# Two of every 54 edge tiles of the first layer fetched by TensorE with one-hot source columns over streamed node rows; the order flags by transposes

## The diff under test

In the first layer the iterations 1 to 84 are taken in 28 runs of three. In each run GpSimd leaves out the first two tiles of the last block (2 of 54). Their 256 source numbers are spread over all partitions (a diagonal by VectorE, a matmul with ones, a copy by ScalarE). All 49 tiles of 128 node rows of `x` are streamed in 17 groups of three from HBM, on ScalarE's DMA queue, through three buffers. For each group VectorE compares the source numbers with the node numbers of the group (one instruction, 128x768), and TensorE adds six float32 matmuls of 128x160 (one for each node tile and picked edge tile) into two banks; 98 matmuls make a run. ScalarE copies the two banks into the block buffer before the block's sums. The groups are placed one to a block. The loops of all engines are unrolled by three. Besides this, the flags' two measures are turned by TensorE transposes, not by a DMA through HBM; the weight table `fc1` of the second layer is spread later, straight from SBUF; `plain0` has one buffer in place of two.

```diff
+RUN = 3
+PICKED = 2
+GROUPS = [range(lo, min(lo + 3, NT)) for lo in range(0, NT, 3)]
...
-        def gather_block(pool, i, q, first, table, loaded, landed, freed):
+        def gather_block(pool, i, q, first, table, loaded, landed, freed, skipped=0):
...
-            for k in range(K):
+            for k in range(skipped, K):
...
+                    with pool.Fori(0, RUNS) as b:
+                        for n in range(RUN):
+                            for q in range(U):
+                                gather_block(pool, b * RUN + (n + 1), q, False, table, loaded, landed, freed,
+                                             PICKED if table is not y_dram and picking((n, b), q) else 0)
...
+                def load_group(b, g):
+
+                    if g >= 3:
+                        wait_apart(act, pick_done, picks_before(b, g - 2))
...
+                    act.dma_start(pick_rows[g % 3][:, 0:len(tiles), :], a["x"][tiles[0] * P:(tiles[-1] + 1) * P, :].rearrange("(r p) d -> p r d", p=P))\
+                       .then_inc(pick_loaded[g % 3], 16)
...
+                        if picking(pick, q):
+                            wait_apart(act, pick_done, picks_before(pick[1], len(GROUPS)))
+                            act.activation(gat[U - 1][:, 0:PICKED, :], pick_out, ACT.Copy).then_inc(pick_out_set, 1)
...
+                def pick_group(b, g):
+
+                    wait_apart(pe, pick_hot_set, b * len(GROUPS) + (g + 1))
+                    wait_apart(pe, pick_loaded[g % 3], b * (16 * PER_RUN[g % 3]) + (16 * (g // 3) + 16))
+                    for r, t in enumerate(GROUPS[g]):
+                        for k in range(PICKED):
+                            mm = pe.matmul(pick_out[:, k, :], pick_hot[g % 2][:, r, k * P:k * P + P], pick_rows[g % 3][:, r, :],
+                                           start=(t == 0), stop=(t == NT - 1))
+                    mm.then_inc(pick_done, 1)
...
+                        if picking(pick, q):
+                            wait_apart(pe, pick_out_set, pick[1] + 1)
                         block_sums(pe, 0, sum_bank(s), gat[q], hot[s]).then_inc(summed[0], 1)
...
+                        for g in groups_at(pick, q):
+                            pick_group(pick[1], g)
...
+                def pick_onehots(b, g):
...
+                    dve.tensor_tensor(pick_hot[g % 2][:, 0:n, :], pick_src.rearrange("p (o k) e -> p o (k e)", o=1).to_broadcast([P, n, PICKED * P]),
+                                      node_ids[:, tiles[0]:tiles[0] + n].rearrange("p (r o) -> p r o", o=1).to_broadcast([P, n, PICKED * P]),
+                                      ALU.is_equal).then_inc(pick_hot_set, 1)
```

More of the change, by code:

```diff
@@ L42 @@
 NE = ITERS - EARLY
+RUN = 3
+PICKED = 2
+GROUPS = [range(lo, min(lo + 3, NT)) for lo in range(0, NT, 3)]
+PICK_HALF = 2 * RUN - 1
 EPS = 1e-5
@@ L86, in build @@
         ROOM = 11248
+        KEPT = 10700
         work = sb("work", [P, ROOM])
@@ L117, in build @@
         rad = [carve(BE // 2, 6 * NB).bitcast(BF16) for _ in range(U)]
+        pick_rows = [work[:, shared0 + 480 + 480 * n:shared0 + 960 + 480 * n].rearrange("p (r d) -> p r d", d=D) for n in range(3)]
+        pick_hot = [work[:, prod0 + 768 * n:prod0 + 768 * n + 768].rearrange("p (r e) -> p r e", r=3) for n in range(2)]
+        pick_diag = work[:, prod0 + 1536:prod0 + 1792].rearrange("p (k e) -> p k e", k=PICKED)
+        pick_src = pick_diag
+        assert PICKED * P == 256 and prod0 + 1792 <= prod0 + 2 * K * ZW and used[0] == shared0 + 480 * 4
+        used[0] = KEPT
+        fc1_in, fc1_rest = carve(NR, NB), carve(NR, NB)
+        fc1_parts = carve(3 * NR // 2, NB).bitcast(BF16).rearrange("p (m n) -> p m n", m=3)
+        node_numbers, pick_idx, ones = carve(NT), carve(PICKED).bitcast(I32), carve(P)
         after_loop = [[], []]
@@ L140, in build @@
         banks = [psum_all[:, n, :] for n in range(8)]
-        plain0 = [banks[7][:, s * K * W:(s + 1) * K * W].rearrange("p (k n) -> p k n", k=K) for s in range(2)]
+        plain0 = banks[7][:, 0:K * W].rearrange("p (k n) -> p k n", k=K)
+        node_ids = banks[7][:, K * W:K * W + NT]
         iota0 = banks[7][:, 2 * K * W:2 * K * W + W]
+        pick_out = psum_all[:, 5:5 + PICKED, 0:D]
+        pick_spread = banks[6][:, 0:PICKED * P].rearrange("p (k e) -> p k e", k=PICKED)
         none0 = banks[7][0:RP, 2 * K * W + W:2 * K * W + W + 1].to_broadcast([RP, RN])
@@ L184, in load_flags, with iterations, chunks @@
             return [engine.value_load(flags[0:1, n:n + 1], min_val=0, max_val=1) for n in range(3)]
[L186 to L191, removed]
+        def iterations(engine, body, ending, found=None, before_flags=lambda: None, run=1):
+            def chunks(b, lo, tile):
+                for n in range(run):
+                    body(lo + n, False, False, None if tile is None else tile + n, (n, b) if run > 1 else None)
+            runs, late_runs = (EARLY - 1) // run, (ITERS - 1 - EARLY) // run
+            assert (EARLY - 1) % run == 0
+            body(0, True, False, None, None)
+            with engine.Fori(0, runs) as b:
+                chunks(b, b * run + 1, None)
             before_flags()
@@ L195, in iterations @@
             with engine.If(in_order):
[L196 to L199, removed]
+                chunks(runs, EARLY, 0)
+                with engine.Fori(0, late_runs - 1) as m:
+                    chunks(m + (runs + 1), m * run + (EARLY + run), m * run + run)
+                for i in range(EARLY + late_runs * run, ITERS):
+                    body(i, False, i == ITERS - 1, i - EARLY, None)
@@ L200, in iterations @@
                 ending()
             with engine.If(late):
-                with engine.Fori(EARLY, ITERS - 1) as i:
-                    body(i, False, False, None)
-                body(ITERS - 1, False, True, None)
-            return found
-        def refill_indices(sp, i, h, loaded, landed):
+                with engine.Fori(0, late_runs) as m:
+                    chunks(m + runs, m * run + EARLY, None)
+                for i in range(EARLY + late_runs * run, ITERS):
+                    body(i, False, i == ITERS - 1, None, None)
@@ new lines, in iterations, with picking, group_of, groups_at @@
+            return found
+        def picking(pick, q):
+            return pick is not None and pick[0] == RUN - 1 and q == U - 1
+        def group_of(pick, q):
+            g = None if pick is None else pick[0] * U + q - 1
+            return g if g is not None and 0 <= g < len(GROUPS) - 1 else None
+        def groups_at(pick, q):
+            g = group_of(pick, q)
+            return [] if g is None else [g, g + 1] if g == len(GROUPS) - 2 else [g]
+        def landed_by(i, s, pick):
+            if s < U - 1 or pick == ():
+                return i * (16 * K) + 16 * K
+            if pick is None:
+                return (i + 1) * 16 * K - i // RUN * 16 * PICKED
+            n, b = pick
+            return b * (16 * (RUN * K - PICKED)) + (16 * K * (n + 2) - 16 * PICKED * (n == RUN - 1))
@@ L640, in build @@
             sem(n) for n in ("mins_found", "bases_found", "margins_found", "diagonals_set", "bases_spread", "bases_set"))
-        rel_found, far_found, measures_stored, measures_loaded, extremes_found, flags_found, flags_set = (
-            sem(n) for n in ("rel_found", "far_found", "measures_stored", "measures_loaded", "extremes_found", "flags_found", "flags_set"))
+        rel_found, far_found, measures_turned, extremes_found, flags_found, flags_set = (
+            sem(n) for n in ("rel_found", "far_found", "measures_turned", "extremes_found", "flags_found", "flags_set"))
         sh_soon_loaded, sh_rest_loaded, rel_all_found = sem("sh_soon_loaded"), sem("sh_rest_loaded"), sem("rel_all_found")
@@ L653, in build, with picks_before @@
         rad_split, fc1_split = ([sem(f"{name}_split{m}") for m in range(4)] for name in ("rad", "fc1"))
-        rad_in_loaded, rad_stored, fc1_in_loaded, fc1_stored = (
-            sem(n) for n in ("rad_in_loaded", "rad_stored", "fc1_in_loaded", "fc1_stored"))
+        rad_in_loaded, rad_stored, fc1_in_loaded, fc1_loaded = (
+            sem(n) for n in ("rad_in_loaded", "rad_stored", "fc1_in_loaded", "fc1_loaded"))
+        pick_idx_loaded, pick_diag_set, pick_spread_done, pick_src_set, pick_hot_set, pick_done, pick_out_set = (
+            sem(n) for n in ("pick_idx_loaded", "pick_diag_set", "pick_spread_done", "pick_src_set", "pick_hot_set", "pick_done", "pick_out_set"))
+        pick_loaded = [sem(f"pick_loaded{n}") for n in range(3)]
+        PER_RUN = [sum(g % 3 == n for g in range(len(GROUPS))) for n in range(3)]
+        def picks_before(b, g):
+            return b * len(GROUPS) + (PICK_CREDIT + g)
+        PICK_CREDIT = 3
+        RUNS = (ITERS - 1) // RUN
         used[0] = shared0
@@ L660, in build @@
         least, margin, far = carve(1, ITERS), carve(1, ITERS), carve(1)
-        far_row, margin_row = carve(P, 1), carve(ITERS, 1)
         extremes, found_flags = carve(2, 1), carve(4, 1)
```

(138 more changed lines are left out.)

17 lines of the change are left out of this document (9 added, 8 removed).

## The program it belongs to

```python
def _L0_gnn_ref(x, sh, W1, W2, W3, W4, W5, Ws, Wv, edge_index):
    src, dst = (edge_index[0], edge_index[1])
    s = x[:, :MUL0]; v = x[:, MUL0:].reshape(n, MUL1, 3)
    ss, vv = (s[src], v[src])                       # the gather of the first layer
    ...                                             # messages m, linear in (ss, vv) and in sh
    m_agg = jax.ops.segment_sum(m, dst, num_segments=n)
    ...                                             # Ws, Wv, relu, plus x
x = _layernorm(x + _L0_gnn_ref(x, edge_attr_4, ..., edge_index))
x = _layernorm(x + _L1_gnn_ref(x, node_vec1, src, dst, edge_attr_4, edge_attr_10, ...))
```

## Baseline

| what | value |
|---|---|
| time, median of 3 runs | 3958.69 us (3952.94 to 3960.15) |
| the profiled execution: its time / its span | 3956.58 us / 3954.8 us |
| TensorE busy (matmul) | 3169.4 us, 80% |
| VectorE busy | 2018.0 us, 51% |
| ScalarE busy | 487.2 us, 12% |
| GpSimd busy | 2962.5 us, 75% |
| GpSimd, longest wait (for the node rows stored at the end of the first layer) | 16.5 us |
| mean granted TensorE clock | 0.825 |

### Profiler output for the unedited kernel

How to read it: one execution, slowest core, us unless ns; L and a number is a source line. 1 busy time by engine, 2 the same in 40 slices (tenths; PEclk the granted TensorE clock), 3 DMA queues, 4 the chain that set the end, 5 groups by cost and what they waited for, 6 DMA issues and landing times.

```text
span 3954.8 us, 105295 instructions
## 1 busy us (share of the span) xinstructions
PE 3169.4 (80%) x35999; PEld 2737.4 (69%) x35999; DVE 2018.0 (51%) x5658; ACT 487.2 (12%) x1135; POOL 2962.5 (75%) x3134
## 2 busy tenths in 40 slices
PE   5666666666666766666699999999999999999998
PEld 4555555555555655555577777777788888888887
DVE  4333333334444444444455655555666666666665
ACT  2000000000111111111111111111112212222122
POOL 7777777777777777777677777777777777777776
PEclk7555555556777777777899999999999999999999
DMA  5333333333333333333333333333333333333333
GB/s 121 78 75 76 77 75 78 75 76 83 88 88 88 86 87 88 88 88 85 87 77 78 78 78 79 79 78 78 79 85 85 84 87 85 86 84 85 87 85 74
DMA packets 324581, 327.78 MB, mean 83 GB/s; under 512 B 152989, under 2 KB 274184, under 8 KB 324328
## 3 DMA queue, kind: packets, MB, share of 16 engines
q0 software_dynamic: 150048, 256.28, 27.1%
q1 hardware_dynamic: 171903, 70.65, 7.6%
q10 hardware_dynamic: 2592, 0.36, 0.1%
HBM read 302.90 MB, written 24.06 MB: 83 GB/s over the span
## 4 chain that ended last, share of the span: by engine, by line
POOL 55%; issue 33%; PE 5%; DMA 4%; POOLq 1%; DVE 1%; SPq 1%; DVEq 0%; ACT 0%; ACTq 0%
POOL work L222 55%; PE psum_all L277 2%; DMA work<-in_x,idx 2%; DMA work<-y_dram,idx 1%; PE psum_all L281 1%; DMA work<-in_x 1%; POOLq L170 0%; PE psum_all L411 0%; PE psum_all L288 0%; DMA idx<-in_src 0%; POOLq L800 0%; POOLq L172 0%; DVE work L267 0%; PE psum_all L430 0%; DVE work L236 0%
## 5 line engine op out<-in xcount | busy, mean ns | idle before, releaser
L222 POOL DMA_INDIRECT work<-y_dram,idx x1563 | 1482.5, 949 | 492.3 <-issue 442.9
L222 POOL DMA_INDIRECT work<-in_x,idx x1563 | 1479.1, 946 | 480.0 <-issue 460.4
L277 PE MATMUL psum_all<-work 128*128 128x128 f32 x6252 | 1199.7, 341 | 750.7 <-DMA work<-in_x,idx 382.7
L277 PEld LDWEIGHTS psum_all<-work 128*128 128x128 f32 x6252 | 1009.6, 239 | 912.0 <-issue 383.0
L301 DVE TENSOR_TENSOR acc<-acc,psum_all 128x160 f32 x1042 | 328.5, 315 | 678.3 <-PE psum_all L281 581.2
L1029 PE MATMUL psum_all<-fc,work 100*128 100x192 f32 x3126 | 649.4, 344 | 0.0
L263 DVE TENSOR_TENSOR work<-psum_all,work 128x384 f32<-128x384 f32 x521 | 290.6, 558 | 642.8 <-DMA work<-y_dram,idx 635.6
L1029 PEld LDWEIGHTS psum_all<-fc,work 100*128 100x128 f32 x3126 | 495.3, 190 | 90.7 <-issue 90.7
L281 PEld LDWEIGHTS psum_all<-work 128*32 128x32 f32 x12504 | 367.0, 137 | 98.9 <-issue 78.2
L281 PE MATMUL psum_all<-work 128*32 128x32 f32 x12504 | 432.7, 229 | 0.0
L267 DVE TENSOR_TENSOR work<-psum_all,work 128x288 f32<-128x288 f32 x1042 | 423.3, 448 | 0.0
(11 more groups left out here) (93 smaller groups left out, 1205.5 us busy)
## 6 DMA issues: line engine op xcount, KB each, us to landing
work<-in_x,idx POOLq DMA_INDIRECT x1563
work<-y_dram,idx POOLq DMA_INDIRECT x1563
rad_dram<-work SPq DMA_DIRECT2D x261, 45.0 KB
work<-rad_dram SPq DMA_DIRECT2D x521, 22.5 KB
work<-rad_dram SPq DMA_DIRECT2D x521, 15.0 KB
work<-rad_dram SPq DMA_DIRECT2D x521, 7.5 KB
work<-in_radial SPq DMA_DIRECT2D x87, 90.0 KB
idx<-in_src SPq DMA_DIRECT2D x348, 4.5 KB
```

The lines of the kernel that those rows point to most:

```text
L222: pool.indirect_dma_start(gat[q][:, k, :], None, table, bass.IndirectOffsetOnAxis(idx[h][:, t:t + 1], 0)).then_inc(landed[q], 16)
L277: pe.matmul(bank[0].rearrange("p (j n) -> p j n", j=4), rows[:, k, 0:P], hots[:, k, 1:5, :], start=(k == 0), stop=(k == K - 1))
```

## Forecast, written ahead of the run

GpSimd's gathers were taken to bound the first layer: 13 early runs x 2.5 = 33 us plus 15 later ones x 1.3 = 20 us, together 53 us saved, gave 3906 us, range 3885 to 3950.

## On the chip

Faster: a run takes 1.7% less time than it did.

The changed kernel takes 3887.39 us (3886.37 to 3890.14, 4 runs), the kernel before 3956.22 us beside it: a ratio of 0.9827, with a 95% interval of 0.981 to 0.9844. The profiled execution has a span of 3885.3 us. Of the four executions of the later kernel with 147 pick matmuls a run, one took 7190.25 us at a mean granted clock of 0.542 and is left out of its time, since the other three took 4299.41 to 4306.00 us at 0.965 to 0.967.

What follows compares the result with a forecast made beforehand.

Steps and rivals of the forecast that it cites:

- The bound: First layer: GpSimd's chain of 1,563 gathers, 1.25 us apart, sets the time; 56 fewer save 70 us, all on the path.
- TensorE fits, and at full clock: First layer: 60 to 66 us of TensorE work in a 65 us run, fitting barely and only at full clock.
- a block at full clock: TensorE in the first layer: a block costs some 1.7 us at full clock, 18 of them 31 us.
- the half saving of the later part: First layer's later half: node tiles add some 2.5 us an iteration; 15 runs save 1.3 us each, 20 us.
- The fear: First layer: clock does not stay full, TensorE paces at some 70 us a run, about 4030 us; chance of slower 0.11.
- VectorE and DMA fit: First layer, per run: VectorE's 17 instructions of about 1.1 us add 19 us; streamed rows add 4 MB, 62 GB/s; both fit.
- The flags were called off the path: The flags' step was said to be off the path; no saving was counted for it.

## Afterwards

### Why the prediction was right, and which term of it was off

**The bound was read rightly.** The prediction said that GpSimd's chain of indirect gathers, one every 1.25 us, sets the first layer, and that 56 fewer of them are worth 70 us. That is the main cause of the measured 69 us (3956.2 to 3887.4 us): with all gathers put back and every pick still computed the kernel took 3959.5 us, with the gathers left out and no picks at all 3881.3 us. Leaving them out was worth 72 us by these medians, with the picks and without.

**TensorE fits, and at full clock.** The prediction asked whether 60 to 66 us of TensorE work fit into a run of 65 us, and expected the clock to rise. The granted clock rose from 0.51 and 0.77 to 0.95 and 0.99 in the two parts of the layer, and TensorE was busy 89% and 94% of them. The Trainium skill, "TensorE: Matmul & The Clock Gate", Part 1, says that the throttled state is the default and that activity releases it; the trace agrees. The higher clock is what makes the work fit, but it brings no time: at 0.92 and 0.98 with all gathers the kernel stayed at 3959.5 us, and at 0.55 and 0.79 with the gathers left out the gain was whole.

**The term that was off: a block at full clock, and with it the half saving of the later part.** The prediction took 1.7 us for a block's sums at full clock and 0.30 to 0.36 us for a pick matmul, together 60 to 66 us a run, and only half the saving (20 us) from the iterations that also finish node tiles. By its own terms that half does not follow: with three times 2.5 us for the node tiles TensorE would need 67.5 to 73.5 us, not "at or a little over 65", and against 67.5 us a run before there would be no saving there or a loss. The trace has 1.34 us for a block and 0.29 us for a pick matmul. I had let only the 128-column matmuls shrink; the 24 records of 32 columns shrink as well, from 0.86 us (60.41 to 61.27 us in TensorE's timeline before, at the lower level) to 0.57 us. A late run is then 18 x 1.34 + 98 x 0.29 = 52.5 us, and three times 2.7 us for the node tiles (1.46 + 0.27 + 0.99 us between starts in the timeline) make 60.7; the window from 1,100 to 1,400 us shows TensorE busy 287 of 300 us, 62 us of a run of 65.1. That is under the gathers' 65, so the late part saved as much as the early one, and the time was 3887, not 3906 us. The range began at 3885 us, so the time lay only 2 us inside it: the full saving of 70 us was nearly ruled out by a term that was too large, and that the range held it is in part luck.

**The fear was real, though.** The prediction's way to the other side, TensorE pacing the layer, is only a few microseconds a run away: with two thirds of the pick matmuls streaming 240 columns in place of 160, a late run took 71.9 us and the whole kernel 4027.8 us, against 3969.8 us of the kernel before beside it. There the granted clock was 0.97 and 1.00, so what made TensorE the pace was its work and not a clock that did not stay full.

**VectorE and DMA fit, nearly free.** The comparisons of 768 elements took 0.95 us each, not 1.1, and DMA's share rose from 0.32 to 0.54 without making the mean gather more than 2 ns longer. Computing the picks cost 6.1 to 6.5 us in the two pairs of kernels, of which the longer gathers are 3 us; what makes up the other 3 was not isolated (the wait between the layers was longer by 3 us in one pair and 1 us in the other).

**The flags were called off the path; they and the other side changes were worth some 4 us.** With the side changes alone (the flags by transposes, the later spread of `fc1`, one `plain0` buffer, the unrolled loops) the kernel took 3953.0 us against 3957.5, a gain of 0.4 to 8 us by the interval. Before, TensorE waited 8.9 us, until 56.1 us, for the rows of a gather to land, VectorE stood still until 58.7 us for TensorE's sums, and GpSimd then waited 3.6 us near 60 us for a buffer. From 46 to 56 us the DMA engines were busy 0.95 of the time, against 0.33 in the kernel with the side changes alone, where the stall is gone. I took the step that sets the flags to be late enough to matter to nobody, and did not look at the transfers that prepare the flags and `fc1`, which are issued from 37 to 56 us. That one of these held up the gathers is not shown, and which of the side changes did it was not tried.

### What to carry to other kernels

When one engine issues transfers at a fixed pace and never waits, count its instructions: each one taken out is worth its full spacing (here 1.25 us), as long as the engines that pay for it keep room. Here 98 matmuls paid for two tiles of rows. Size that other engine at the clock that it will have once it is loaded, from starts in the timeline, for all its shapes; then test how far the edge is, because here an eighth more TensorE work (70 in place of 62 us a run) was already too much in the later part. And look at the instruction queue too when a loop grows: here it moved 277 packets in place of 56 in the kernel that lost most.

### What the runs showed of the hardware that was not expected

- A gather of 128 rows in the first layer took GpSimd 946 to 951 ns on average, with 0.30 us between two, at shares of the DMA engines from 0.32 to 0.58. The Trainium skill, "DMA: Bandwidth & Descriptors", section "SWDGE vs HWDGE vs iDMA", says that software on GpSimd computes the descriptors of the DMAs that are issued from it. The nearly unmoved length is in line with that, and does not prove it.
- Records of 32 columns were 24 ns apart at full clock (0.57 us for 24) and 36 ns at the lower level. The Trainium skill, "TensorE: Matmul & The Clock Gate", Part 1, gives about 25 ns as the floor between starts, measured at 32 columns and full clock; the trace agrees to within 1 ns.
- TensorE's loop seems to have an edge in length. With 147 pick matmuls a run in place of 98 the instruction queue moved 277 packets of 16 KB in place of 56, 105 of them in the 924 us from 956 to 1,880 us in place of 7. TensorE stood still 6.8 us at one turn of a run, and 4.9 us a run on average, with nothing to wait for that the profile shows; 1.3 us a run in the changed kernel. From TensorE's 62 + 49 x 0.29 = 76 us for a late run and 58 + 14 = 72 us for an early one, against the gathers' 65, the kernel should have taken 3887 + 15 x 11 + 13 x 7 = 4143 us (an estimate from these rows); it took 4304, some 160 us or 5.8 us a run more. With wider matmuls and no more instructions there were 74 packets and 1.9 us of such standing still a run. Where the edge lies was not measured, and that the fetch of instructions causes the stand-still is inferred from the packets and from what is missing, a releaser.
